# Rows 4 to 6 of the last image tile added by accumulating DMAs in two halves of 64 partitions

### What is the reference?

```python
# x: (128, 64, 64, 128), depthwise 3x3 convolution, then an 8x8 mean pooling
y = conv_general_dilated(x, conv_w, (1, 1), padding=[(1, 1), (1, 1)],
                         dimension_numbers=('NHWC', 'HWIO', 'NHWC'), feature_group_count=128) + conv_b
h = reduce_window(y, 0.0, add, (1, 8, 8, 1), (1, 8, 8, 1), 'VALID') / 64   # 64 tokens of 128 channels per image
h = concatenate([cls_tok, h], axis=1)
h = h + attn(layernorm(h))      # three stages of causal convolution by FFT, each times a projection
h = h + ffn(layernorm(h))       # 8 experts of 128 -> 512 -> 128, gelu, the best two weighted, two more layernorms
```

### What does the change do?

Tile 7 joins the tiles whose rows 4, 5 and 6 are added by accumulating DMAs. It loads rows 1, 2, 3, 0 and 7 (ten DMAs of 256 KB in place of sixteen); POOL issues six accumulating DMAs of 64 partitions each, two per row; DVE does two row adds in place of five. The scheduler counts 1900 ns of POOL for the pair. `loaded`, `row_plan` and `last_user` follow from `SUM_TILES`.

```diff
-SUM_TILES = (4, 5, 6)
+SUM_TILES = (4, 5, 6, 7)
...
+def row_pieces(t):
+
+    first = GROUP_START[GROUP_OF[t]] * IMG * NWIN
+    if plain(GROUP_OF[t]):
+        return [(half * P // 2, P // 2, first, half) for half in range(2)]
+    return [(0, P, first, t - GROUP_START[GROUP_OF[t]])]
...
 def sums_landed(t, n):
 
     dst = SUMMED[n][0]
-    return 1 + sum(u < t and place(u, r) == place(t, dst) for u in SUM_TILES for r, _ in SUMMED)
+    return sum(len(row_pieces(u)) for u in SUM_TILES for r, _ in SUMMED if u <= t and place(u, r) == place(t, dst))
...
-                put("POOL", 950, w - 9, "issue_sum", t, n, [(f"landed{t}_{n}", t, n)])
+                put("POOL", 950 if nt > 1 else 1900, w - 9, "issue_sum", t, n, [(f"landed{t}_{n}", t, n)])
...
                 if stage == "issue_sum":
                     dst, src = SUMMED[k]
-                    first = GROUP_START[GROUP_OF[g]] * IMG * NWIN
-                    half = g - GROUP_START[GROUP_OF[g]]
                     eng.wait_ge(x_row[place(g, dst)], XROW * landings(g, dst))
-                    eng.dma_start(xb[:, place(g, dst), :],
-                                  windows[first:first + BLOCKS, src, half * HALF:(half + 1) * HALF],
-                                  accum_op=ALU.add).then_inc(x_sum[place(g, dst)], XROW)
+                    for p0, np_, first, half in row_pieces(g):
+                        eng.dma_start(xb[p0:p0 + np_, place(g, dst), :],
+                                      windows[first:first + np_ // HALF, src, half * HALF:(half + 1) * HALF],
+                                      accum_op=ALU.add).then_inc(x_sum[place(g, dst)], XROW)
```

### Where does the old version spend its time?

The page is one execution under the profiler, slowest core; times in us unless marked ns, Lnnn a source line. Parts: engine busy times, 40 slices in busy tenths (PEclk is TensorE's granted clock), DMA queues, the critical chain, the costliest instruction groups (busy, mean ns, idle before and its releaser), DMA issues.

```text
span 259.0 us, 4701 instructions; the slowest of 8 cores (253.6 to 259.0 us)
## 1 busy us (share of the span) xinstructions
PE 215.0 (83%) x1659; PEld 196.1 (76%) x1659; DVE 165.3 (64%) x473; ACT 111.9 (43%) x309; POOL 98.5 (38%) x131
## 2 busy tenths in 40 slices
PE   0039949999689999299999896999999999999960
PEld 0015948899588877199979895879999999989850
DVE  0035998999995878788996999898650534231000
ACT  0005405003884600451544154664249856568740
POOL 0000783015699538910512037611112452124433
PEclk9999999999999999869999997999999999999996
DMA  3999997999999998999999900210000000000000
GB/s 74 221 283 263 361 327 240 314 269 316 216 339 350 326 330 202 176 187 261 285 269 271 235 13 0 94 20 3 0 4 0 1 12 11 3 0 0 17 7 10
DMA packets 15927, 40.87 MB, mean 158 GB/s; under 512 B 3072, under 2 KB 5152, under 8 KB 15904
## 3 DMA queue, kind: packets, MB, share of 16 engines
q1 hardware_dynamic: 11600, 33.14, 41.7%
q0 software_dynamic: 1296, 4.72, 10.0%
q10 hardware_dynamic: 3008, 2.71, 4.5%
HBM read 40.03 MB, written 0.53 MB: 157 GB/s over the span
## 4 chain that ended last, share of the span: by engine, by line
PE 44%; DVE 22%; DMA 15%; issue 6%; POOL 4%; ACT 4%; ACTq 4%; POOLq 0%; DVEq 0%
PE bank L721 43%; DMA xb<-in_x 15%; DVE xb L1187 6%; DVE xb L1205 4%; DVE xb L1216 2%; ACT hid L926 2%; ACTq L955 2%; POOL rstd L630 1%; DVE prod L1296 1%; DVE terms L1233 1%; ACTq L574 1%; POOL xb L694 1%; DVE terms L1230 1%; DVE bn L1091 1%; DVE prod L1304 1%
## 5 line engine op out<-in xcount | busy, mean ns | idle before, releaser
L926 ACT ACTIVATE hid<-bank,b1s 128x256 f32<-128x256 f32 (+2 forms) x160 | 57.5, 435 | 47.7 <-PE bank L721 45.3
L721 PE MATMUL bank<-w2s,hid 128*128 128x128 f32 x512 | 64.7, 275 | 1.0 <-ACT scaled L926 1.0
L721 PEld LDWEIGHTS bank<-w2s,hid 128*128 128x128 f32 x512 | 60.8, 192 | 1.2 <-ACT hid L926 1.2
L707 POOL TENSOR_TENSOR acc<-acc,scaled 128x256 f32<-128x256 f32 (+1 forms) x40 | 28.9, 724 | 67.1 <-ACT scaled L926 66.0
L1187 DVE TENSOR_TENSOR xb<-xb 128x1024 f32<-128x1024 f32 x31 | 39.7, 1290 | 6.0 <-DMA xb<-in_x 5.7
L721 PE MATMUL bank<-xn_hi,w_hi 128*128 128x256 f32 x96 | 32.1, 334 | 0.9 <-ACT hid L926 0.4
L1205 DVE TENSOR_TENSOR xb<-xb 128x384 f32<-128x384 f32 (+2 forms) x32 | 29.2, 911 | 0.7
L721 PE MATMUL bank<-xn_lo,w_hi 128*128 128x256 f32 x96 | 27.6, 288 | 0.0
L721 PE MATMUL bank<-xn_hi,w_lo 128*128 128x256 f32 x96 | 27.6, 288 | 0.0
L721 PE MATMUL bank<-wc,ident_sb 128*128 128x128 f32 x220 | 26.9, 276 | 0.0
L721 PEld LDWEIGHTS bank<-wc,ident_sb 128*128 128x128 f32 x220 | 25.7, 192 | 0.7 <-issue 0.7
(11 more groups left out here) (131 smaller groups left out, 330.6 us busy)
## 6 DMA issues: line engine op xcount, KB each, us to landing
xb<-in_x SPq DMA_DIRECT2D x39, 512.0 KB, 12.6
xb<-in_x SPq DMA_DIRECT2D x24, 256.0 KB, 14.9
xb<-in_x POOLq DMA_DIRECT2D x9, 512.0 KB, 8.5
xb<-in_x ACTq DMA_DIRECT2D x8, 256.0 KB, 16.0
w_stage<-in_w SPq DMA_DIRECT2D x8, 256.0 KB, 14.6
w2s<-in_w SPq DMA_DIRECT2D x8, 256.0 KB, 14.7
spread_sb<-in_whole SPq DMA_DIRECT2D x1, 576.0 KB, 3.3
out_dram<-ot ACTq DMA_DIRECT2D x6, 64.0 KB, 2.1
```

The costliest lines, as they stand in the source:

```text
L707: eng.tensor_tensor(acc[:, g % 2, 0:nt], acc[:, g % 2, 0:nt], scaled[:, k % 2, 0:nt, :], ALU.add)\
L721: return nc.tensor.matmul(o, lhsT, rhs, start=start, stop=stop)
L926: return nc.scalar.activation(o, i, f, **kw)
```

### How fast was the old version?

| what | value |
|---|---|
| time, median of 3 | 262.03 us (261.97 to 262.37) |
| profiled execution, its own time | 261.06 us |
| span in that profile, slowest core | 259.0 us |
| spans of the 8 cores | 253.6 to 259.0 us |
| PE busy | 215.0 us (83%) |
| DVE busy | 165.3 us (64%) |
| ACT busy | 111.9 us (43%) |
| POOL busy | 98.5 us (38%) |
| DMA | 40.87 MB, of which 4.72 MB on the software queue |

### Did it help?

New time over old: 1.024, so slower.

The change made the kernel slower: 268.17 us (median of 4, 267.03 to 268.98) against 262.20 us, a ratio of 1.024 (95% interval 1.020 to 1.028), some 6 us. The prediction said 261.0 us.

The account below looks back on a forecast made before the run. It took full DMA engines as the bound up to about 150 us and nearly full TensorE from 140 us. Gains of 0.4 and 0.8 us, less some 0.2 us for a changed order, gave 261.0 us, range 258.6 to 263.6.

Parts of the forecast that it names:

- less some 0.2 us for a changed order: Deduction from the forecast gain of 1.2 us, for the order changing; put at some 0.2 us.
- DVE loses 3.7 us, nearly all of it off the path, some 0.4 us on it: Three row adds of 1.22 us removed from DVE; TensorE bounds there, so only 0.4 us gained, from the hole at 165 to 170 us.
- Tile 6's sum lands 1 us earlier and gives 0.8 us: Six tile 7 loads put off; tile 6's accumulating DMA lands some 1 us earlier, TensorE's 2.19 us hole ends 0.8 us earlier.
- Six issues fall into GpSimd's idle time: The six new issues on POOL were claimed to lie off the path, inside its idle 10.56 us.
- The rival that was named: Tile 7's sums land after 160 us, adds precede group 2's gate: DVE and TensorE stand 2 us, 264 us; slower overall 0.28.

### Why was the prediction wrong?

- **Outcome.** 261.0 us were predicted; 268.17 us were measured against 262.20 us, a ratio of 1.024 (1.020 to 1.028), outside the range of 258.6 to 263.6 us. The kernel became 6 us slower where a gain of 1.0 us was forecast (0.4 and 0.8 us of gain, less 0.2 us for the order).
- **The step that failed** is "less some 0.2 us for a changed order", a term that was put at next to nothing with no reason given. It cost about 6 us. The scheduler reads the changed estimates and makes new lists for all engines, from tile 5 on. With the whole order of the kernel before and all the new DMAs, and their issues behind group 1's fourth add, the time was 0.995 of the time before (0.991 to 1.000). With the new order and the old data path it was 1.042 (1.035 to 1.050), and 5.0 us of that loss came ahead of group 2's gate. So the main cause of the slowdown is the new order and not the accumulating DMAs.
- **What in the order costs most.** Two entries put a wait for image rows in front of group 2's spectral stages. How late group 2 is shows in the way from group 1's gate matmuls to group 2's (medians over the 8 cores of one execution): 50.5 us before and 56.0 us after. On VectorE a row add of tile 6 moved ahead of group 2's first products and waited 3.29 us on one core (2.37 to 4.41 us over all eight) for tile 6's accumulating DMA, until 13.6 us after its issue. On GpSimd the first issues of tile 7 moved ahead of the inversion of group 2's deviation; on the slowest core they waited 5.35 us for a row (2.12 to 6.28 us over all eight). The issues are enough by themselves: with nothing but them early in the old order the ratio was 1.022 (1.013 to 1.030) and that way 57.1 us. For the row add this is shown less cleanly, as no run had it alone early in the old order: with the new order and no issues for tile 7 (old data path) the way was 55.5 us. Putting back only the row add gave 55.6 us, since GpSimd's wait was still there; putting back both gave 52.3 us and a ratio of 1.012 (1.003 to 1.020). So the waits cover each other and don't add up.
- **The rest.** The late part of the new order costs too: with the old order only up to group 2's gate the ratio was 1.007 (1.003 to 1.011), 2.8 us above the old order throughout on the same chip. Group 2's gate waited 1.48 us for ScalarE, which had group 3's pooling ahead of `xn`, and the granted clock from 160 to 170 us was 0.50 to 0.83 over the cores, where it was 0.98 to 1.00 on seven of eight with the old order. How the 2.8 us split between waits and clock was not measured. The kernel after also has 0.83 from 140 to 150 us on five cores, where all eight had 1.00 before; one of the five idled 2.53 us ahead of the inverse transform, and has 69 matmuls in those 10 us against 90 before.
- **Why the scheduler chose it.** The list is made by estimated durations. It counts 8.0 us for the sum of a row of tile 6, and in its own time that sum is there before the row add is due; on the chip the last of them landed after 13.6 us, while the DMA engines were full. It also gave the inversion only 0.5 us of delay behind tile 7's issues, because in its time tile 7's row has landed by then; on the chip GpSimd waited 2.12 to 6.28 us for it, and in the run with only the row add put back it took 14.4 us from issue to landing on one core. The list's own end moved from 245.8 to 247.8 us; that 2 us warning could have been had from the program alone.
- **"DVE loses 3.7 us, nearly all of it off the path, some 0.4 us on it"** is not contradicted, and not shown: VectorE's busy time fell by 2.4 us from slowest core to slowest core, while the row adds that are left took longer (1.34 against 1.29 us each). With the old order throughout, the kernel took 0.5% less (1.2 us; the interval reaches from 0.1 to 2.3 us, and the medians differ by 0.3 us only), and the way from group 2's gate to the end took 88.5 us in place of 89.0 us, each from one execution.
- **"Tile 6's sum lands 1 us earlier and gives 0.8 us"** was not borne out. On core 5 the time from its issue to the row add was 14.15 us before (125.60 to 139.75 us), 13.72 us after, and 13.64 us with the old order (123.96 to 137.60 us): 0.4 to 0.5 us less and not 1 us. With the old order VectorE still waited for that sum on six of eight cores (0.62 to 2.16 us), before the change on five (0.67 to 2.21 us). From gate to gate nothing was gained (50.6 against 50.5 us).
- **"Six issues fall into GpSimd's idle time"** read an idle time as room in an order that would stay. The room exists: placed there (behind group 1's fourth add), the six issues took 4.99 us with no wait on one core, and 4.41 us of idle time were left. The new list didn't place them there.
- **The rival that was named** (tile 7's sums land too late for VectorE) had the right direction by the wrong wait. In the kernel after no row add of tile 7 waited for a DMA on any core; the waits that cost were those of tile 6's add and of GpSimd for tile 7's plain row.

VectorE and GpSimd take their instructions strictly in order (the Trainium skill, "PSUM — Partial Sum Buffer", section "Engine vs sequencer instructions"). The traces agree: products whose operands were long ready started only behind the add that waited 3.29 us. An accumulating DMA can be issued from GpSimd only (the Trainium skill, "DMA: Bandwidth & Descriptors", section "SWDGE vs HWDGE vs iDMA"); no run here tried another engine, and every one of the fifteen stands in GpSimd's list in the profile.

### What carries over to other kernels?

Where the lists of the engines are made by a scheduler from estimates, a change of one entry is a change of every list: compare the lists first, and look for a wait for data that has moved ahead of work on the path. A DMA issue that waits for another DMA holds all that its engine has behind it, so it belongs into a gap that is longer than its wait, at the measured landing time. And when putting back one of two suspected waits changes nothing, put back both before either is acquitted.

### What did the runs show of the hardware?

While the DMA engines were full (share 1.06 from 130 to 140 us), a 512 KB accumulating DMA of tile 6 was waited for until 13.6 to 14.2 us after its issue on core 5, in the kernels before and after and with the old order; the program counts 8.0 us. The plain row of tile 7 on which GpSimd waited took 14.40 us on one core of the run with only the row add put back, and 15.35 us on one core of the run with only the issues early. On core 5 of the kernel after, the median from issue to landing was 7.0 us for the nine accumulating DMAs of 512 KB and 7.6 us for the six of 256 KB; the two sizes were issued at different times, so what the size alone does is not shown. A pair of issues took GpSimd 1.64 us and six took 4.99 us, some 0.83 us each.
